# A Mamba block with a mixture of experts: u*D moved from GpSimd to ScalarE, the logits read half a slot later, x loaded before a row of C

**Trace summary.** One profiled execution on the slowest core, in us unless ns is written; L12 is line 12 of the kernel. 1 busy time (PEld: TensorE's weight loads), 2 busy tenths in 40 slices (PEclk: granted clock), 3 DMA queues, 4 the chain that ended last, 5 costly groups with the idle time before them and its releaser, 6 DMA issues.

```text
span 4932.1 us, 45773 instructions
## 1 busy us (share of the span) xinstructions
PE 4113.9 (83%) x13184; PEld 2406.5 (49%) x13184; DVE 4441.6 (90%) x5290; ACT 3605.0 (73%) x6882; POOL 3911.0 (79%) x2423
## 2 busy tenths in 40 slices
PE   3358888888888888888888888888888888888899
PEld 1124554555455455455455555455545545545555
DVE  3999999999999999999999999999999999999951
ACT  4577777787777787877778777778777778786653
POOL 3888888888888888888888888888888888888850
PEclk7579999999999999999999999999999999999999
DMA  4898888888888888888888888888888888888850
GB/s 131 167 185 179 170 175 178 174 179 181 172 174 180 175 172 177 180 173 179 175 168 182 184 171 176 178 173 180 180 174 171 181 171 178 177 179 170 177 116 9
DMA packets 284014, 834.92 MB, mean 169 GB/s; under 512 B 32288, under 2 KB 48944, under 8 KB 275056
## 3 DMA queue, kind: packets, MB, share of 16 engines
q0 software_dynamic: 178176, 637.61, 68.0%
q1 hardware_dynamic: 105584, 194.39, 13.3%
HBM read 176.52 MB, written 17.83 MB: 39 GB/s over the span
## 4 chain that ended last, share of the span: by engine, by line
ACT 28%; POOL 19%; DVE 16%; PE 16%; issue 11%; DMA 10%; SPq 0%; POOLq 0%; DVEq 0%; ACTq 0%
POOL hbuf L835 11%; DMA yacc<-hbuf 9%; ACT da L469 7%; DVE hbuf L726 7%; PE f_ps L256 7%; ACT h L520 4%; POOL yacc L881 3%; PE f_ps L290 3%; POOL yacc L845 3%; DVE dbu_ps L716 3%; DVE dtu L702 3%; PE r_ps L298 2%; ACT o_n L512 2%; ACT dtu L600 2%; DVE t_acc L684 1%
## 5 line engine op out<-in xcount | busy, mean ns | idle before, releaser
L835 POOL TENSOR_TENSOR hbuf<-hbuf,c_s 128x1024 f32<-128x1024 f32 x1024 | 2652.4, 2590 | 276.0 <-DVE hbuf L726 272.0
L726 DVE TENSOR_TENSOR_SCAN hbuf<-da,dbu_ps 128x512 f32<-128x512 f32 x2048 | 2379.6, 1203 | 105.5 <-DMA yacc<-hbuf 83.9
L469 ACT ACTIVATE da<-dt,vec 128x508 f32<-128x508 f32 x2048 | 1347.2, 708 | 48.2 <-DVE hbuf L726 34.4
L716 DVE TENSOR_TENSOR dbu_ps<-dtu,b_ps 128x512 f32<-128x512 f32 x2048 | 1318.7, 683 | 2.1
L520 ACT ACTIVATE h<-f_ps,bn 128x512 f32<-128x512 f32 x1024 | 782.2, 768 | 672.9 <-PE f_ps L256 669.6
L256 PE MATMUL f_ps<-t_t,w_s 128*128 128x512 f32 x2048 | 1045.5, 645 | 232.7 <-DVE t_acc L684 232.4
L845 POOL DMA_DIRECT2D yacc<-hbuf x1024 | 893.1, 872 | 436.1 <-POOL hbuf L835 288.2
L290 PE MATMUL f_ps<-wo_s,h 128*128 128x256 f32 x4096 | 1064.4, 389 | 0.9 <-ACT h L520 0.9
L256 PE MATMUL f_ps<-h,w_s 128*128 128x512 f32 x2048 | 937.5, 596 | 9.7 <-DVE t_acc L684 9.1
L290 PEld LDWEIGHTS f_ps<-wo_s,h 128*128 128x128 f32 x4096 | 755.0, 195 | 199.6 <-issue 113.2
L256 PEld LDWEIGHTS f_ps<-t_t,w_s 128*128 128x128 f32 x2048 | 398.8, 202 | 720.3 <-issue 389.2
(11 more groups left out here) (86 smaller groups left out, 3298.2 us busy)
## 6 DMA issues: line engine op xcount, KB each, us to landing
yacc<-hbuf POOLq DMA_DIRECT2D x1024, 512.0 KB, 5.7
c_s<-c_hbm SPq DMA_DIRECT2D x512, 256.0 KB, 3.6
dt<-yacc POOLq DMA_DIRECT2D x32, 1024.0 KB, 8.6
dt<-zs POOLq DMA_DIRECT2D x32, 1024.0 KB, 10.1
x_in<-in_x SPq DMA_DIRECT2D x32, 512.0 KB, 12.1
t_acc<-in_x SPq DMA_DIRECT2D x32, 512.0 KB, 6.2
t_acc<-row POOLq DMA_DIRECT2D x32, 512.0 KB, 7.7
t_acc<-o_n POOLq DMA_DIRECT2D x32, 512.0 KB, 7.1
```

Source lines behind the costliest of these rows:

```text
L469: ins = act.activation(by_time(da[s % 2][:, d, :], 1), by_time(dt[par][:, d, :], 1), ACT.Exp, scale=a_neg[:, d, s:s + 1])
L716: dve.tensor_tensor(dbu_ps[:, c % 2, :], dtu[par][:, c, :], b_ps[s % 2][:, :], ALU.mult).then_inc(dbu_done, 1)
L726: dve.tensor_tensor_scan(hbuf[s % 2][:, c, :], da[s % 2][:, c, :], dbu_ps[:, c % 2, :], 0.0, ALU.mult, ALU.add).then_inc(scan_done, 1)
L835: pool.tensor_tensor(h, h, c, ALU.mult).then_inc(hp_done, 1)
```

**Old kernel.**

| | before |
|---|---|
| median of 3 runs | 4934.42 us (4932.44 to 4939.98) |
| the profiled execution, time / span | 4934.07 us / 4932.1 us |
| VectorE (DVE) busy | 4441.6 us, 90% |
| TensorE (PE) busy | 4113.9 us, 83% |
| GpSimd (POOL) busy | 3911.0 us, 79% |
| ScalarE (ACT) busy | 3605.0 us, 73% |
| scans, L726, 2048 of them | 2379.6 us |
| products with C, L835, 1024 of them | 2652.4 us |
| u*D on GpSimd, L881, 128 of them | 1840 ns median of one |
| x to landing, 32 transfers of 512 KB | 12.1 us median |

**Computes.**

```python
xz = ln(x) @ W_in.T;  xp, z = split(xz)            # 256 -> 2 x 512
u  = silu(causal_conv4(xp) + b_conv)
dt_raw, B, C = split(u @ W_xproj.T)                # 16, 16, 16
dt = softplus(dt_raw @ W_dt.T + b_dt)
for t in range(128):                               # one state of 512 x 16 for each of 128 sequences
    h = h * exp(dt[t] * A) + dt[t] * B[t] * u[t]
    y[t] = (h * C[t]).sum(state)
y = (y + u * D_param) * silu(z)
x = x + ln(y @ W_out.T) * gamma + beta
w = softmax(mean_over_batch(ln(x)) @ Wr + br)      # 8 experts
x = x + sum_e w_e * (relu(bn2(relu(bn1(ln(x) @ W1_e)) @ W2_e)) @ Wo_e + bo_e)
```

**Modification.** The product u*D, four instructions in slot 13, goes from GpSimd to ScalarE, behind the softmax's Exp, with a wait for the transfer that still reads `yacc`. VectorE computes the logits after the first two scans of slot 13, not after the last of slot 12. On SyncE's queue the load of x in slot 1 stands ahead of the load of the row of C for the next slot, not behind it.

```diff
@@ SyncE
                 for s in range(DS):
+                    if s == 1 and project and not (isinstance(k, int) and k == NG - 2):
+                        sp.wait_ge(xt_ps, 2 * (k + 2))
+                        sp.dma_start(tiled(x_in), x_rows(xv, k + 2)).then_inc(x_loaded, 16)
                     if scan and s < DS - 1:
                         load_c(k, par, s + 1)
...
-                    if s == 1 and project and not (isinstance(k, int) and k == NG - 2):
-                        sp.wait_ge(xt_ps, 2 * (k + 2))
-                        sp.dma_start(tiled(x_in), x_rows(xv, k + 2)).then_inc(x_loaded, 16)
@@ ScalarE
                         act.activation(lg[:, :, :], lg[:, :, :], ACT.Exp).then_inc(sm_exp, 1)
+                    if project and s == 13:
+                        act.wait_ge(comp_added, 16 * (p + 1))
+                        for d in range(DC):
+                            ins = act.activation(yacc[1 - par][:, d, :], u[:, d, :], ACT.Identity,
+                                                 scale=vec[:, V_D + d:V_D + d + 1])
+                        ins.then_inc(skip_ready, 1)
@@ VectorE
                     if weighs:
                         weigh(q, par, s // 2, 1)
+                    if mix and s == 13:
+                        logits()
...
-                    if mix and s == 12:
-                        logits()
@@ GpSimd
-                    if project and s == 13:
-                        for d in range(DC):
-                            ins = pool.tensor_scalar(yacc[1 - par][:, d, :], dtu[1 - par][:, d, :],
-                                                     vec[:, V_D + d:V_D + d + 1], None, ALU.mult)
-                        ins.then_inc(skip_ready, 1)
```

**Outcome.** About level: a run takes 0.49% less time than it did.

The changed kernel takes 4915.36 us (median of 5 runs, 4909.51 to 4917.61), the kernel before 4935.01 us in the same comparison: a ratio of 0.9951 with a 95% interval of 0.994 to 0.9962. It is faster by about 20 us, not by the 84 us that were forecast, and 4915 us lies above the range.

What follows compares the result with a forecast made beforehand. VectorE, busy for 90% of the span, was taken to set the pace; its idle times of 83.9 + 39.5 = 123.4 us bound the gain (4811 us). About two thirds, 84 us, was expected: 4850 us, range 4800 to 4910.

Steps and rivals of the forecast that it cites:

- two of its idle times: VectorE's waits before the scan (83.9 us) and before the logits (39.5 us), 123.4 us together, taken as the most to win.
- the wait for the adding transfers: VectorE's idle time before the scan until the scan buffer's accumulating transfer has landed: 83.9 us, counted as winnable.
- the wait before the logits: VectorE's idle time for the routing matmuls: 39.5 us, to go behind half a slot of VectorE's own work.
- the discount of a third: About two thirds of 123.4 us expected, 84 us: some transfers still land late, some won time becomes waits for TensorE.
- all that is added is ScalarE's: Four activations of 128x512 on ScalarE, about 0.56 us each, 2.2 us, fit its 2.39 us idle time after two decays.
- GpSimd's 6.45 us on u*D: In slot 13, u*D between two products puts GpSimd behind and delays transfers freeing the scan buffer; regained in 32 groups.
- the earlier x: Load of x ahead of the row of C: removes at most 21.5 us of a ScalarE wait, counted as nothing.
- The feared late row of C: Row of C behind x lands 2 us late for GpSimd, experts delayed: about 4960 us; slower by over 0.2%, chance 0.09.

**Why the prediction was wrong.**

The prediction said that VectorE sets the pace, that two of its idle times, 123.4 us in sum, could go, and that about two thirds, 84 us, would. This part held: the wait for the adding transfers fell by 62.3 us and the wait before the logits by 35.1 us, 97.4 us together. One reason for the discount of a third did not come true, that won time would turn into waits for TensorE: VectorE's wait for the experts' matmuls stayed (225.9 and 224.4 us).

The step that failed is the next one, that all that is added is ScalarE's, 2.2 us a group which fit in a gap. ScalarE's part was right in its effect (u*D took 2.55 us there, not 2.2 us, and delayed nothing that the trace shows). But 83.5 us were added on VectorE, which runs the very same instructions: its busy time went from 4441.6 to 4525.1 us. The prediction took the durations of VectorE's instructions as fixed. They are not, for those that read two tensors from SBUF: these stand still until a product of GpSimd that is under way has ended, and the profile shows this as a long instruction. So it is not so, as was said of the kernel before, that the engines meet only at semaphores. The subtraction of the maximum from the logits went from 0.94 to 2.29 us, the product that makes the experts' shares from 1.05 to 2.08 us: 75.8 us between them, beside 83.5 us of busy time in all. Two larger products of the same kind grew by 15.9 us, and small decreases elsewhere, with instructions that overlap at their ends, make up the difference.

That is the main cause of the small gain, and it was shown by taking it away: with the logits left in PSUM, so that the subtraction has one input in SBUF (and TensorE's next projection waits for it), the changed kernel took 4788.67 us, 127 us less. The subtraction's own fall to 0.17 us gives 67.5 us of that. The rest is chance and not design: the shares' product and dt*u (u times dt, at the end of slot 15) now meet GpSimd's products later or not at all, and shrank by 64.6 us. With both small products taken away from VectorE instead, the changed kernel took 4828.55 us, 87 us less. The rival, that ScalarE and TensorE hold a turn at its length whatever VectorE does, can't give those 127 us.

- The wait before the logits was to go "because half a slot of VectorE's own work now stands ahead of the logits": the wait went, its worth didn't come. (The longest wait, 4.4 us, which the prediction compared with half a slot, is that of the last turn, which has no scans; it is the one that stayed.) Before, VectorE waited, in one turn, 1.43 us for the routing matmuls and then reached the subtraction late in GpSimd's product, with 0.62 us to stand; after, it comes just as the product begins and stands for all of it. With the logits alone moved, the wait fell by 35.1 us, the subtraction grew by 43.3 us, and the kernel gained only 10 us.
- GpSimd's 6.45 us on u*D did hold the transfers back: with u*D alone on ScalarE the scans' wait fell from 83.9 to 21.2 us. The kernel gained only 27 us, since the shares' product grew by 36.7 us. Before the change GpSimd was in u*D or already behind at these moments, and the standing still was hidden: taking the two small products off the kernel before brought 3 us, within its error, as VectorE then waited 51.5 us longer for the transfers. At 4908.0 us (4900.34 to 4914.71), u*D alone did as well as the whole change (4909.51 to 4917.61): no run shows that the logits' and x's parts added to it.
- "I count nothing for" the earlier x: alone it made the kernel 23 us slower, with the gating by z waiting 61.7 us for the adding transfers instead of 25.1 us. The feared late row of C wasn't the reason: x was issued within about 0.1 us of the group's last adding transfer, which the gating waits for and which landed after 8.7 us instead of 5.7 us. In the whole change x is issued 1.9 us after that transfer, which lands after 5.8 us, and the gating waits are 13.9 us, so no such cost of x shows there; the whole change without x was not run. The three parts alone add to -27 - 10 + 23 = -14 us, against -20 us for the whole.

The Trainium skill says, in "SBUF — State Buffer", section "Who interferes with whom", that a VectorE instruction with two SBUF inputs contends with a GpSimd instruction that reads SBUF. In the section "Summary: rules for kernel authors" of the same page the Trainium skill says that the second of the two to issue is fully blocked until the first finishes. The traces agree on the blocking: 2.34 us for 16 elements per partition, ending 0.04 us after GpSimd's product, and 0.17 us beside such a product once one input lies in PSUM. On the order they agree but for near starts, of which the last part tells.

The kernel before had the sign of it: in 32 equal instructions the subtraction took from 176 to 2186 ns, median 908 ns. An instruction of fixed shape that varied twelvefold was waiting for something.

**What to carry to other kernels.**

When work leaves GpSimd, list VectorE's instructions with two SBUF inputs nearby: their duration is a matter of when they meet GpSimd, and a won wait can turn into a longer instruction that the table of waits doesn't show. Compare minimum and median of equal instructions before a duration is put into a sum, and compare busy time, not only idle time, of an engine that runs the same program. An input that is in PSUM already can be read from there, so that the instruction has one SBUF input: in the changed kernel that took 127 us off. It pays only where VectorE is the limit, as taking both small products off VectorE in the kernel before changed nothing.

**What the runs showed of the hardware.**

- The standing still goes both ways and alternates. In one slot 15 of the kernel before, dt*u begins at 2570.12 us while a product of GpSimd is under way until 2571.00 us, and ends at 2573.16 us. GpSimd's next product, begun at 2571.91 us, takes 3.48 us instead of 2.33 us and ends at 2575.39 us, 2.23 us after dt*u.
- It is as dear for 16 elements per partition as for 2048: up to 2.84 us in one subtraction, where the work takes 0.17 us, and up to 4.67 us in one dt*u of the kernel before, where the work takes 2.29 us.
- Which of two near starts goes first can't be read from the recorded starts. In the changed kernel three small products on VectorE, the one of 2.84 us among them, begin 0.11 to 0.14 us before GpSimd's product and stand still all the same; two dt*u that begin 0.56 us before it run their 2.28 us, and GpSimd's product takes 3.94 us.
- The load of x, 512 KB, lands 12.1 us after its issue where it follows another load of 512 KB on its queue by 0.43 us, and 6.2 us after it where it is issued alone ahead of that load; issued so, it still made the kernel 23 us slower.
